# Four graph layers on one core: column sums over nodes without edges taken from node rows by TensorE, in place of a gathered correction

### What does this kernel compute?

```python
x = ln(x + L0(x))   # message passing, sums by dst
x = ln(x + L1(x))   # attention over edges and self loops, 4 heads
x = ln(x + L2(x))   # attention over edges, 8 heads, batch norm over all nodes
x = ln(x + L3(x))   # edge filters, sums by dst

# L2, the layer that the change is about
q, k, v, e = heads(x @ Wq + bq), heads(x @ Wk + bk), heads(x @ Wv + bv), heads(ea16 @ We + be)
logits = (q[dst] * (k[src] + e)).sum(-1) / sqrt(DH)
p = exp(logits - segment_max(logits, dst)[dst])
alpha = p / (segment_sum(p, dst)[dst] + 1e-16)
o = segment_sum(alpha[:, :, None] * (v[src] + e), dst)    # 0 for a node without edges
x_r = x @ Wskip + bskip
g = sigmoid(concat([o, x_r, o - x_r]) @ Wbeta)
u = g * x_r + (1 - g) * o
u = (u - u.mean(axis=0)) * rsqrt(u.var(axis=0) + 1e-5) * gamma + beta_bn
out = where(u >= 0, u, 0.01 * u)
```

### What was edited?

The table TU, the gathers from it and UG are gone, as are the sums in the dense pass. From the map (its first number is below N where a node has no edges) a 0/1 mask UM is made between layers 0 and 1. In layer 2 each pair also loads two node blocks of u rows from T3 (columns 0 to 63); PE multiplies the rows by the mask column to get sums of u, ACT squares the rows in place, PE sums them again, and ACT copies the four columns to STATU. The stages own, dT, dm, ds, dq leave the chain of layer 2. ACT makes both row copies at its end, instead of DVE one. The second half's softmax rows lie at partitions 64 to 71 instead of 32 to 39. PACE is drawn anew for d1 and l2. Deleted also are URING and the waits for it.

```diff
         # SyncE, dense pass: 12 stores a block, not 16
-                    store_rows_of(PD, l, rows_in_order(TU, node_at(b, half)), row_tile(ROWS[l], 2 * D)[:, half, :, 0:D])
...
         # SyncE, layer 2
-                load_rows(P2, l, turn_tile(DTILE[l], 0), UG[q, :, :].rearrange("p (j c) -> p j c", j=J))
-                loads12(P2, i, l, q, own_x2, SAME, FIRST, NEGP, 32)
-                for half, hs in enumerate(HALF):
-                    load(P2, l, S[l][2][hs, :], mask_of(LAST, 64, q, half))
+                loads12(P2, i, l, q, own_x2, SAME, FIRST, NEGP, 64)
+
+            def u_rows(i, l):
+                sp.wait_ge(urow_steps[l], (i * UROW_STEPS) + UROWS_DONE)
+                sp.nop(nofuse=True)
+                q = pair(i, l)
+                sp.dma_start(UMQ[l][0:TE, :], UMD[:, bass.ds(q, 1), :].rearrange("p n c -> p (n c)")).then_inc(urows_in[l], 16)
+                for k, o in enumerate(UROWS[l]):
+                    rows = node_rows(T3, q * 2 + k)
+                    for ps in PARTS:
+                        for half in range(2):
+                            sp.dma_start(o[ps].rearrange("p (h j c) -> p h j c", h=2, j=J)[:, half],
+                                         rows[ps, half, :, 0:D]).then_inc(urows_in[l], 16)
...
         # GpSimd, layer 1 and layer 2
                 gather(P1, l, TILE, D, T1, LASTC, NQ - 1 - n_)
-                u_gather(n_)
...
-            gathers(P2, "dT", [(FIRSTC, TILE, D, T2, (0, 1)), (DSTC, DTILE, D, TU, (1,))])
+            gathers(P2, "tT", [(FIRSTC, TILE, D, T2)])
...
         # TensorE, between layers 0 and 1
+            for k in range(2 * J):
+                last = t.transpose(PA[k // J][0:TE, k % J * MP:(k % J + 1) * MP],
+                                   MX[k // 2][0:MP, k % 2 * TE:(k % 2 + 1) * TE], IDN[0:MP, 0:MP])
+            last.then_inc(ptr, 1)
+            t.wait_ge(starts, 5)
...
         # TensorE, layer 2
+            def u_sums(P, i, l, place, bank_free, step, col):
+                if (yield P.place(place)):
+                    if not step:
+                        t.wait_ge(urows_in[l], i * (16 * 9) + 16 * 9)
+                    t.wait_ge(urow_steps[l], (i * UROW_STEPS) + (UROWS_DONE + step))
+                    after(P, i, l, bank_free, True)
+                    for c in range(2 * J):
+                        k, h, j = c // J, c // 2 % 2, c % 2 * 2
+                        m = (2 * h + k) * J + j
+                        last = mm(PB[l][:, W + col:W + col + 2], UROWS[l][k][0:TE, c % J * 128:(c % J + 1) * 128],
+                                  UMQ[l][0:TE, m:m + 2], c == 0, c == 2 * J - 1)
+                    last.then_inc(urow_steps[l], 1)
...
-                yield from both_tiles(P, i, l, 16, 3 * J)
-                yield from pe(P, i, l, "own", lambda l: turn(PA[l], lambda j: DTILE[l][0:TE, j * 128:(j + 1) * 128]))
+                yield from both_tiles(P, i, l, 12, 2 * J)
...
+                yield from u_sums(P, i, l, "mc0", "qk", 0, 0)
+                yield from u_sums(P, i, l, "dr", "qk", 3, 2)
...
         # ScalarE, dense pass and layer 2
-                yield from sum_of(P, i, l, STATD, 0, MB, "u")
-                yield from sum_of(P, i, l, STATD, 1, MB, "us")
...
-                yield from sum_of(P, i, l, STATF, 0, Y, "dm")
-                yield from sum_of(P, i, l, STATF, 1, Y, "hold0")
...
+                if (yield P.place("mx0")):
+                    a.wait_ge(urow_steps[l], (i * UROW_STEPS) + (UROWS_DONE + 1))
+                    for o in UROWS[l]:
+                        a.activation(o[0:TE, :], o[0:TE, :], ACT.Square).then_inc(urow_steps[l], 1)
...
+                    a.activation(STATU[:, :, bass.ds(pair(i, l), 1)], PB[l][:, W:W + 4], ACT.Copy).then_inc(urow_steps[l], 1)
...
                 yield from each(P, i, l, "outT", lambda l: xu_rows(l, 0), lambda l: turned_rows(PB[l]), ACT.Copy)
+                yield from each(P, i, l, "outT", lambda l: xu_rows(l, 1), lambda l: turned_rows(PA[l]), ACT.Copy)
...
         # VectorE, layer 2
-                yield from tt(P, i, l, "dT", on(Y), on(PA), lambda l: S[l][2], ALU.mult)
...
-                    d.tensor_copy(xu_rows(l, 1), turned_rows(PA[l])).then_inc(P.s[l], 1)
```

More of the change, by code:

```diff
@@ L40 @@
 EPS = 1e-5
-HR = 101
+HR, QR = 101, 72
 WALL_COLUMNS = 3968
@@ L114, in program @@
         XG, G3 = (nc.dram_tensor(n, (NQ, TE, 1024), F32).ap() for n in ("XG", "G3"))
-        UG = nc.dram_tensor("UG", (NQ, TE, 256), F32).ap()
         XE, UE = (nc.dram_tensor(n, (D, E), F32).ap() for n in ("XE", "UE"))
-        TU = nc.dram_tensor("TU", (N, D), F32).ap()
         MAP = nc.dram_tensor("MAP", (N, 2), I32).ap()
+        UMD = nc.dram_tensor("UMD", (TE, NQ, 4 * J), F32).ap()
         MASKS = nc.dram_tensor("MASKS", (6, E), F32).ap()
@@ L164, in program @@
         v = {n: VEC[:, k:k + 1] for k, n in enumerate(vec_names)}
-        STATD = sb("STATD", [128, 2, NB])
         STATE = sb("STATE", [128, 2, NQ])
-        STATF = sb("STATF", [128, 2, NQ])
+        STATU = sb("STATU", [128, 4, NQ])
+        UM = sb("UM", [TE, NQ, 4 * J])
+        UMQ = lanes("UMQ", 4 * J)
         SUMS = sb("SUMS", [128, 4])
@@ L172, in program @@
         ADD2 = MC[1][:, 0:128]
+        USUMS = MC[1][:, 128:130]
         ONES = BIG2[1][:, 128:256]
         B4 = sb("B4", [128, 2 * H1 * D])
-        B8 = sb("B8", [64, 128])
-        HSEL = sb("HSEL", [128, 40])
+        B8 = sb("B8", [QR, 128])
+        HSEL = sb("HSEL", [128, QR])
         CAR = sb("CAR", [128, 10])
@@ L185, in program @@
         MAPBUF = [b[0:MP, 0:W].bitcast(I32) for b in WD]
-        URING = [sb(f"URING{k}", [TE, 256]) for k in range(2)]
-        DTILE = [b[:, 512:1024] for b in BIG1]
+        UROWS = [(BIG1[l][:, 512:1024], BIG2[l][:, 0:512]) for l in range(L)]
+        MAPTILE = [b[0:MP, 0:W].bitcast(I32) for b in RW]
         XIN1, UIN1 = ([b[:, c:c + W] for b in BIG1] for c in (0, 512))
@@ L202, in program @@
         spread_steps = [sem(f"spread_steps{l}") for l in range(L)]
-        u_in, u_out = ([sem(f"{n}{l}") for l in range(2)] for n in ("u_in", "u_out"))
+        urows_in, urow_steps = ([sem(f"{n}{l}") for l in range(L)] for n in ("urows_in", "urow_steps"))
         late_mask = [sem(f"late_mask{l}") for l in range(L)]
@@ L270, in program @@
                    *elu_steps[1:], *ln_names(3), "res3", *ln_names(4), "outT2", "xr", "rows2", "xrb",
-                   *gate_steps, "u", "outT3", "us", "rows3", "uq")
+                   *gate_steps, "u", "outT3", "rows3")
         P1 = Phase("l1", *edges, "tT", "cat", "hold0", "hold1", "logit", "lg", "leaky", "mc0", "mx0", "mc1",
@@ L277, in program @@
                    *elu_steps[:-1], *ln_names(3), "res3", *ln_names(4), *out_steps)
-        P2 = Phase("l2", *edges, "tT", "cat", "own", "dT", "dm", "ds", "hold0", "dq", "hold1", "q", "qb", "kv", "qk", "vc", "logit", "lg",
+        P2 = Phase("l2", *edges, "tT", "cat", "own", "hold0", "hold1", "q", "qb", "kv", "qk", "vc", "logit", "lg",
                    "mc0", "mx0", "mc1", "mx1", "dr", "drn", "dw", "exp", "den0", "den1", "b", "wv", "s0", "s1",
@@ L285, in program @@
         P4 = Phase("d3", *nodes, "lin", "lrelu", *ln_names(1), *ln_names(2), *out_steps)
-        for P_, n_ in ((P0, 2), (P1, 4), (P2, 2), (PD, 16), (P4, 4)):
+        for P_, n_ in ((P0, 2), (P1, 4), (P2, 2), (PD, 12), (P4, 4)):
             P_.stores, P_.credit = n_, n_
@@ L328, in program @@
         SPREAD_STEPS, SPREAD_FIRST = 4, 1
+        UROW_STEPS, UROWS_DONE = 5, 4
         def row_tile(buf, cols):
@@ L495, in stores3 @@
                     store_rows_of(PD, l, node_rows(T2, b)[:, half], row_tile(ROWS[l], 2 * D)[:, half, :, D:2 * D])
-                    store_rows_of(PD, l, rows_in_order(TU, node_at(b, half)), row_tile(ROWS[l], 2 * D)[:, half, :, 0:D])
                     store(PD, l, XN[:, bass.ds(node_at(b, half), W)], H[l][hs, :])
                     store(PD, l, UN[:, bass.ds(node_at(b, half), W)], MB[l][hs, :])
-            run(PD, loadsD, "res1", ("rows1", stores1), ("uq", stores3))
+            run(PD, loadsD, "res1", ("rows1", stores1), ("rows3", stores3))
             wait_phase_done(sp, PD)
@@ L524, in _ @@
             run(P0, loads0, "agg1", ("last", more0), ("rows", lambda i, l: store_rows(P0, T1, i, l, D)))
+            for k in range(4):
+                sp.wait_ge(map_moved[k], 16 * (NT // 4))
+            for k, b in enumerate(MAPTILE):
+                sp.dma_start(b, map_v[:, k * W:(k + 1) * W]).then_inc(pdma, 16)
             wait_phase_done(sp, P0)
+            sp.wait_ge(starts, 5)
+            sp.dma_start(UMD[:, :, :], UM[:, :, :]).then_inc(pdma, 16)
             first_credit(P1)
@@ L557, in _, with more_u @@
             first_credit(P2)
-            for k in range(2):
-                sp.wait_ge(u_out[k], 16 * (NQ // 2))
             def loads2(i, l):
                 q = pair(i, l)
-                load_rows(P2, l, turn_tile(DTILE[l], 0), UG[q, :, :].rearrange("p (j c) -> p j c", j=J))
```

(95 more changed lines are left out.)

### What does the profiler show before the change?

How to read it: one execution, slowest core, us unless ns; L and a number is a source line. 1 busy time by engine, 2 the same in 40 slices (tenths; PEclk the granted TensorE clock), 3 DMA queues, 4 the chain that set the end, 5 groups by cost and what they waited for, 6 DMA issues and landing times.

```text
span 6377.9 us, 82404 instructions
## 1 busy us (share of the span) xinstructions
PE 5303.7 (83%) x14469; PEld 2387.8 (37%) x14469; DVE 4696.0 (74%) x7174; ACT 3719.4 (58%) x6456; POOL 4754.7 (75%) x3807
## 2 busy tenths in 40 slices
PE   3888989986997888988889857777777789788887
PEld 2444444443443333333333323333333344333433
DVE  2666666664785888888888848888888444478886
ACT  1888888885664344444444424444444677688886
POOL 4888888878887888888888638766762688877777
PEclk9999999998998999999999977877777899899998
DMA  2777777778775222222222124555553799965553
GB/s 52 183 185 185 186 186 186 189 173 145 147 147 109 47 49 47 49 51 51 50 48 48 35 64 124 131 133 131 137 126 98 170 216 217 211 136 113 115 118 68
DMA packets 1003348, 774.30 MB, mean 121 GB/s; under 512 B 708340, under 2 KB 910768, under 8 KB 1003195
## 3 DMA queue, kind: packets, MB, share of 16 engines
q1 hardware_dynamic: 813594, 611.76, 40.0%
q0 software_dynamic: 189600, 161.13, 13.3%
HBM read 417.82 MB, written 354.40 MB: 121 GB/s over the span
## 4 chain that ended last, share of the span: by engine, by line
PE 37%; DVE 17%; SPq 17%; issue 13%; ACT 9%; POOL 3%; DMA 3%; DVEq 1%; ACTq 0%; POOLq 0%
PE PA L873 21%; PE PB L873 13%; SPq L473 10%; ACT SQ L1126 5%; SPq L458 4%; DVE XD L1400 3%; SPq L461 2%; DVE MX L1400 2%; DMA UN<-MB 1%; DVE H L1400 1%; PE PA L958 1%; POOL TILE L720 1%; POOL MAPV L736 1%; DVE RW L1426 1%; DVE Y L1400 1%
## 5 line engine op out<-in xcount | busy, mean ns | idle before, releaser
L720 POOL DMA_INDIRECT TILE<-T,MAPV x800 | 1074.4, 1343 | 464.4 <-issue 360.6
L1126 ACT ACTIVATE SQ<-SQ 128x500 f32<-128x500 f32 (+2 forms) x1800 | 1091.7, 616 | 108.6 <-DVE SQ L1469 67.9
L1126 ACT ACTIVATE SQ<-PA,VEC 128x500 f32<-128x500 f32 x950 | 638.3, 672 | 478.2 <-PE PA L873 360.8
L839 POOL DMA_INDIRECT out<-ROWS,SCATI x400 | 530.7, 1327 | 219.8 <-issue 118.2
L736 POOL DMA_INDIRECT BIG<-T,MAPV x400 | 488.3, 1221 | 250.4 <-issue 250.4
L873 PE MATMUL PA<-SQ,AVG 128*128 128x500 f32 x1200 | 644.4, 624 | 22.4 <-ACT SQ L1126 20.2
L736 POOL DMA_INDIRECT BIG<-x,DSTI x400 | 505.9, 1265 | 183.0 <-issue 121.3
L873 PE MATMUL PA<-XD,WALL 128*128 128x500 f32 x1000 | 552.9, 637 | 74.5 <-DVE XD L1400 43.6
L736 POOL DMA_INDIRECT MAPV<-MAP,SRCI x400 | 517.2, 1293 | 123.6 <-issue 121.3
L736 POOL DMA_INDIRECT BIG<-x,SRCI x400 | 504.5, 1261 | 122.0 <-issue 122.0
L767 POOL DMA_INDIRECT MAP<-MAPV,SCATI x400 | 498.7, 1247 | 122.0 <-issue 116.5
(11 more groups left out here) (282 smaller groups left out, 11913.7 us busy)
## 6 DMA issues: line engine op xcount, KB each, us to landing
T<-ROWS SPq DMA_DIRECT2D x150, 448.0 KB
MA<-MASKS SPq DMA_DIRECT2D x400, 125.0 KB
T<-ROWS SPq DMA_DIRECT2D x300, 112.0 KB
XD<-xT SPq DMA_DIRECT2D x200, 125.0 KB
XG<-BIG POOLq DMA_DIRECT2D x50, 500.0 KB, 4.9
XN<-H SPq DMA_DIRECT2D x200, 125.0 KB
UN<-MB SPq DMA_DIRECT2D x200, 125.0 KB
MB<-MASKS SPq DMA_DIRECT2D x200, 125.0 KB
```

The lines of the kernel that those rows point to most:

```text
L720: g.indirect_dma_start(tile[l][0:TE, c:c + cols], None, table, bass.IndirectOffsetOnAxis(index(q * J2 + h * J + j), 0)).then_inc(P.got[l], 16)
L839: g.indirect_dma_start(out, bass.IndirectOffsetOnAxis(SCATC(q * J2 + h * J + j), 0), ROWS[l][0:TE, c:c + D], None, bounds_check=N - 1, oob ...
L1126: a.activation(o(l), in_(l), f, **kw).then_inc(P.s[l], 1)
```

### How long did it take before?

| | |
|---|---|
| time, median of 3 (lowest, highest) | 6386.23 us (6379.41, 6388.45) |
| profiled execution, its span | 6379.6 us, 6377.9 us |
| PE, DVE, ACT, POOL busy share of the span | 83%, 74%, 58%, 75% |
| 4 stores of TU per block | issued 165.8 to 1555.4 us |
| map scatters (MAP<-MAPV), first and last start | 1375.2, 1994.2 us |
| map gathers (MAPV<-MAP), first and last start | 1997.8, 3595.8 us |
| first gather of layer 1's rows (TILE<-T) starts | 2022.6 us |
| longest wait of PE for that, from 1550 to 2200 us | 20.9 us |
| layer 2, same stage on a lane four pairs on | 4440.35, 4532.47, 4624.63 us |

### What did the forecast say?

The prediction took GpSimd as the bound until layer 1, PE and VectorE in layer 1's steady state, and VectorE in layer 2. Gains of 10 + 25 + 50 = 85 us gave 6300 us, range 6230 to 6365.

### Faster or slower?

The changed kernel takes 6451.27 us, median of three (6435.17 to 6458.63), against 6386.23 us: a ratio of 1.01, 95% interval 1.0067 to 1.0132. It is slower. The profiled execution of it, the longest of the three, has a span of 6456.8 us, against 6377.9 us: 78.9 us more, where the medians lie 65.0 us apart.

| | before | after |
|---|---|---|
| last store of the dense pass (UN) | 1556.4 | 1515.1 |
| first gather of layer 1's rows | 2022.6 | 2013.2 |
| first gather of layer 2's rows | 3760.6 | 3743.2 |
| first store of XE in layer 2 | 3853.2 | 3850.5 |
| last store of XE in layer 2 | 4974.6 | 5055.8 |

What follows compares the result with a forecast made beforehand.

Steps and rivals of the forecast that it cites:

- Layer 2 gains 50 us: Layer 2: VectorE loses 1.36 us of a 23.0 us pair, at most 68 us; after other engines' queues, 50 us gained.
- The way to the other side: Layer 2: 16 products and nine transfers ahead of work VectorE awaits; 24.5 us a pair, about 6430 us; slower 0.10.
- Until layer 1 starts, 10 us: Dense pass and layer 0 end some 80 us earlier, but GpSimd's gathers and scatters lose nearly all; 10 us gained.
- The filling of lanes, 25 us: Lanes fill at GpSimd's pace with fewer u gathers: about 20 us gained in layer 1, 5 more where layer 2 fills.
- Rows on 72 partitions instead of 40: Softmax rows: wider rows cost no engine time, as only partitions are added.

### Why was the prediction wrong?

**The main cause.** The change puts 16 small products for each pair of tiles on TensorE (PE) in layer 2, each with 128 columns of u rows as weights and two mask columns moving. With their weight loads, 229 to 233 ns each, they hold PE, which was the next fullest engine, and PE replaced VectorE as the bound. Put alone into the kernel before, with no other part of the change, as many such products took it from 6380.14 to 6461.14 us, and layer 2's pair of tiles from 22.9 to 24.5 us; the changed kernel has 24.6. The same number with two weight columns instead of 128 took 6383.74 us. The changed kernel with one product in place of each eight took 6341.05 us.

**"Layer 2 gains 50 us": the step that failed.** The prediction took 1.36 us of VectorE's work from each pair, called that at most 68 us, and charged 18 us of it for all that the other engines got, the 16 products among it. (It read the four transposes that PE loses as 0.31 us each; a group of four held PE for 0.59 to 1.09 us in the kernel before.) VectorE did lose work (264.32 to 225.12 us of 300, or 20.2 to 18.5 us a pair), but the pair grew by 1.7 us. That sum treats PE's idle 68 us of 300, some 5 us a pair, as room for the products' 4 us. It was not room: the kernel before with the products alone had PE busy for 270 of 300 us and was 81 us slower, and in the changed kernel VectorE's waits for PE rose from 30.8 to 151.3 us of 800. The chain of a pair passes PE many times, so what is put into PE's order delays work that VectorE waits for. Nor was the price that of the full clock: PE's mean granted clock was 0.77 there, and a group of eight products took 1.84 us at a granted clock of 1.00 and 3.57 at 0.50.

**The way to the other side that was named is the one that came.** The prediction gave being slower a chance of a tenth, by products of 0.25 us and nine transfers that stand ahead of work that VectorE waits for: about 24.5 us a pair and about 6430 us. Measured were 24.6 us and 6451.27. Its pair was right; its time left some 31 us of gain elsewhere, and 5.0 came between the two profiles. Of its two halves only the products held: without the eight transfers of u rows the pair stayed at 24.5 us and the time at 6431.18.

**Until layer 1 starts, 10 us: right.** The dense pass ended 41 us earlier (with layer 0 the prediction had some 80), and layer 1's first gather came 9.4 us earlier (2022.6 to 2013.2), since GpSimd's 800 gathers and 400 scatters run without a pause beside it. The mechanism was right; that the size fits is in part luck, as the prediction gave no terms for it: 7.7 of the 9.4 us were there at the first map scatter (1375.2 to 1367.5 us), the 800 gathers ahead of it being 7 to 11 ns shorter each.

**The filling of lanes, 25 us: wrong.** Layer 1 gave 8 us more, not 20; its middle is the same (PE busy for 358 of 400 us before and after), and why its filling gave no more stays open. Layer 2's first pairs gave back 14.7 us and did not gain 5: SyncE issues the 36 transfers for the sums, 26.5 us, ahead of the first loads. With the 32 row transfers left out, the first pair stored 27.6 us earlier. That issue order was in the diff and was not read as a cost.

**What the removed work is worth.** With one product in place of each eight, layer 2's 49 pairs took 29 us less than before the change, against 67 from 1.36 us a pair. VectorE then idled 3.5 us a pair instead of 2.7. Which of the newly drawn order, the squares, the transfers and the two products left costs that was not tried. The move of a row copy from VectorE to ScalarE is a gain in the order drawn for it: with the copy put back the changed kernel took 6488.78 us.

On weight loads the Trainium skill, in "TensorE: Matmul & The Clock Gate", section "LDWEIGHTS (loading the stationary operand)", says that the time goes with the weight columns and not with the rows. The traces agree, though not in proportion: 82 ns a load at 2 columns against 229 at 128, with 125 rows both; and in layer 2 of the kernel before, loads of 40 rows by 128 columns took 216 to 266 ns, and of 128 rows by 128 columns 218 to 282.

The Trainium skill, in "Trainium Kernel Development and Optimization", section "Performance Expectations", calls busy matmul time a bad measure of how close a kernel is to the roofline, and the busy share of LDWEIGHTS (beside the share of peak arithmetic) a good one. No run here measures that distance. What PE got more to do stood out more in its weight loads, though: they went from 99 to 150 us of 300 in layer 2, and matmul time from 232 to 255.

### What carries over to other kernels?

Price a small product by its weight columns as well as by what it moves: with 128 weight columns and two moving ones, 16 of them cost 81 us over 50 pairs, and with two weight columns nothing. Idle time of an engine that the chain passes often is not room: here TensorE, busy for 77% of a stage at a mean granted clock of 0.77, became the bound when its busy time rose from 17.7 to 22.1 us a pair. When a bound is lowered by a few per cent, look at what the next engine gets in the same stage, and look also at what is issued ahead of a stage's first loads.

### What did the runs show of the hardware?

PE's clock did not rise with its load: busy for 232 of 300 us in layer 2 before, 255 in the changed kernel and 270 with the products added to the kernel before, it was granted 0.77, 0.74 and 0.75. One and the same group of eight products took 1.84 us at a granted clock of 1.00 (2.4 GHz) and 3.57 us at 0.50 (1.2 GHz), 16 us apart in one trace. In the dense pass the other way about: PE's busy time stayed at 273 of 300 us, and the clock rose from 0.96 to 1.00; which part of the change did that was not tried.

Rows on 72 partitions instead of 40 took no longer, as the prediction said: VectorE's subtraction of 500 columns 669 against 668 ns, ScalarE's exponential of 1000 columns 1028 against 1037.
